# Filling the lower half of the second query operand on ScalarE instead of GpSimd in the steps with two heads per lot

### What does this kernel compute?

```python
xn = ln(x, g_norm)
q = (xn @ Wq).reshape(b, n, HEADS, DIM_HEAD).transpose(0, 2, 1, 3)
kv = xn @ Wkv
k, v = (kv[..., :DIM_HEAD], kv[..., DIM_HEAD:])
...  # null key and value, l2norm of q and k
sim = jnp.einsum('bhid,bjd->bhij', q, k) * SCALE + attn_bias   # causal
attn = jax.nn.softmax(sim, axis=-1)
out = jnp.einsum('bhij,bjd->bhid', attn, v)
x = x + ln(out.transpose(0, 2, 1, 3).reshape(b, n, HEADS * DIM_HEAD) @ Wout, g_out)
```

### Which lines change?

In the 12 steps with two heads per lot, ScalarE writes each group's lower half of `q_ones` straight from PSUM, ahead of its copy into `q_stack`, and GpSimd makes no such copy. In the other steps, and for the very first operands, GpSimd still makes it. TensorE now waits for both operands of a group before the group's first score.

```diff
+def in_pairs(s):
+    return 2 * width(s) <= SEQ
...
                 if m.exists():
-                    for g in range(GROUPS):
+                    for g in range(0 if in_pairs(s) else GROUPS):
                         queries_ones(m, g)
...
                 b, hs = m.c % BATCH, slice(GROUP * g, GROUP * (g + 1))
+                if m.layer is not None and in_pairs(m.c - 1):
+                    act.copy(q_ones[0:DH, b, hs, :].rearrange("p h c -> p (h c)"), misc[g % 2][0:DH, :]
+                             ).then_inc(q_ones_ready, 1)
                 act.copy(q_stack[:, b, hs, :].rearrange("p h c -> p (h c)"), misc[g % 2][:]
                          ).then_inc(q_ready, 1)
...
                     pe.wait_ge(q_ones_ready, step.count(GROUPS, h0 // GROUP + 1))
+                    pe.wait_ge(q_ready, step.count(GROUPS, h0 // GROUP + 1))
```

### Where does the old version spend its time?

How to read it: one execution, slowest core, us unless ns; L and a number is a source line. 1 busy time by engine, 2 the same in 40 slices (tenths; PEclk the granted TensorE clock), 3 DMA queues, 4 the chain that set the end, 5 groups by cost and what they waited for, 6 DMA issues and landing times.

```text
span 688.3 us, 13788 instructions
## 1 busy us (share of the span) xinstructions
PE 620.7 (90%) x4190; PEld 463.0 (67%) x4190; DVE 518.7 (75%) x1767; ACT 466.3 (68%) x1321; POOL 314.9 (46%) x372
## 2 busy tenths in 40 slices
PE   7987966998999999889889999999888989999996
PEld 3556644776776777657667777777655766777774
DVE  3763568777767768788898887877888888787763
ACT  2535544677777787677668668787667867868762
POOL 4232245335324244675666355453766465456200
PEclk9999987999999999999999999999999999999999
DMA  6800406986984100600000000000000000000000
GB/s 164 251 5 1 123 0 160 173 98 178 199 116 179 67 0 5 242 1 1 1 1 1 1 1 1 2 1 2 1 1 6 5 4 2 4 6 2 5 1 8
DMA packets 26920, 34.82 MB, mean 51 GB/s; under 512 B 4816, under 2 KB 15440, under 8 KB 26848
## 3 DMA queue, kind: packets, MB, share of 16 engines
q1 hardware_dynamic: 21424, 25.01, 11.2%
q10 hardware_dynamic: 5424, 8.93, 10.2%
HBM read 25.03 MB, written 8.91 MB: 49 GB/s over the span
## 4 chain that ended last, share of the span: by engine, by line
PE 62%; DVE 15%; issue 11%; ACT 9%; POOL 1%; DMA 1%; ACTq 1%; DVEq 0%; POOLq 0%
PE bank L1200 49%; PE bank L1384 10%; ACT probs L681 3%; DVE probs L1014 3%; PE bank L1426 1%; ACT q_n L653 1%; ACT probs_t L695 1%; DVE o_t L1051 1%; DVE k_split L970 1%; ACT o_t L672 1%; ACT bias L604 1%; DMA m_b<-in_b_t 1%; DVE xn L936 1%; DVE values L960 1%; ACT q_stack L664 1%
## 5 line engine op out<-in xcount | busy, mean ns | idle before, releaser
L681 ACT ACTIVATE probs<-probs,neg_max 128x128 f32<-128x128 f32 (+3 forms) x384 | 215.2, 563 | 84.1 <-DVE neg_max L1014 82.8
L1014 DVE CUSTOM_DVE_ANT_0 probs<-bank,bias,neg_null 128x128 f32<-128x128 f32 (+3 forms) x384 | 202.5, 547 | 91.6 <-PE bank L1200 86.6
L1200 PE MATMUL bank<-keys,q_stack 128*128 128x128 f32 (+3 forms) x384 | 155.6, 417 | 11.6 <-issue 10.4
L695 ACT COPY probs_t<-bank 128x512 f32<-128x512 f32 (+2 forms) x216 | 110.9, 515 | 75.7 <-PE bank L1384 75.2
L1384 PE MATMUL bank<-ident,probs 128*128 128x128 f32 x960 | 153.6, 275 | 1.3 <-ACT probs_t L695 0.9
L1200 PE MATMUL bank<-probs_t,values 128*64 128x256 f32 x960 | 125.5, 391 | 12.2 <-DVE o_t L1051 9.0
L1384 PEld LDWEIGHTS bank<-ident,probs 128*128 128x128 f32 x960 | 116.9, 140 | 18.9 <-issue 1.7
L1200 PE MATMUL bank<-keys,q_ones 128*128 128x128 f32 (+3 forms) x384 | 120.3, 325 | 0.0
L1200 PEld LDWEIGHTS bank<-keys,q_stack 128*128 128x128 f32 x384 | 74.5, 194 | 40.5 <-issue 37.0
L1200 PEld LDWEIGHTS bank<-probs_t,values 128*64 128x64 f32 x960 | 61.3, 137 | 49.5 <-issue 20.4
L1200 PEld LDWEIGHTS bank<-keys,q_ones 128*128 128x128 f32 x384 | 74.3, 193 | 11.3 <-issue 11.3
(11 more groups left out here) (153 smaller groups left out, 903.7 us busy)
## 6 DMA issues: line engine op xcount, KB each, us to landing
rel_bias<-m_bias ACTq DMA_DIRECT2D x2, 4096.0 KB, 46.2
bias<-rel_bias SPq DMA_DIRECT2D x2, 4096.0 KB, 14.1
bias<-in_attn_bias SPq DMA_DIRECT2D x1, 4096.0 KB, 35.0
bias<-in_attn_bias SPq DMA_DIRECT2D x1, 3072.0 KB, 29.9
bias<-in_attn_bias SPq DMA_DIRECT2D x1, 2048.0 KB, 9.6
bias<-in_attn_bias SPq DMA_DIRECT2D x1, 1024.0 KB, 11.3
w_q<-in_w_q SPq DMA_DIRECT2D x1, 1024.0 KB, 5.5
x_res<-in_x SPq DMA_DIRECT2D x2, 256.0 KB, 5.7
```

What stands on the lines that cost most here:

```text
L681: act.activation(probs[:, i % RING, cols], probs[:, i % RING, cols], ACT.Exp, bias=neg_max[:, s % BATCH, h:h + 1], scale=-1.0, accum_out=s ...
L695: act.copy(probs_t[:, i % T_RING, 0:n * w], probs_t_bank[i % 2][:, 0:n * w]).then_inc(copied_scalar, 1)
L1014: dve.tensor_tensor_reduce(probs[:, i % RING, cols], scores_ps[i % 2][:, cols], part[:, h, :], -1.0, neg_null[:, s % BATCH, h:h + 1], ALU. ...
L1200: return pe.matmul(to, stationary, moving, start=start, stop=stop, skip_group_check=True)
```

### How fast was the old version?

| | |
|---|---|
| time, median of 3 runs | 698.44 us (694.92 to 704.04) |
| the profiled execution, its own time | 690.07 us |
| its span | 688.3 us |
| TensorE matmul busy | 620.7 us (90%) |
| VectorE busy | 518.7 us (75%) |
| ScalarE busy | 466.3 us (68%) |
| GpSimd busy | 314.9 us (46%) |
| GpSimd's copies into `q_ones` (line 519) | 96, 56.0 us busy, 611 ns each |
| ScalarE's copies into `q_stack` (line 664) | 96, 51.1 us busy, 582 ns each |
| chain that ended last | TensorE 62%, VectorE 15%, issue 11%, ScalarE 9%, GpSimd 1% |

### What happened to the run time?

Change in run time: +0.61%.

Over 20 runs of each the changed kernel takes 700.40 us and the kernel before 696.27 us, both medians. The ratio is 1.0061, with a 95% interval of 1.0032 to 1.0089: slower by 4.2 us, between 2.2 and 6.2. The profiled execution has a span of 696.4 us. In what follows, medians are of all runs and ratios leave out executions in which the chip was disturbed, so the two can differ by up to 5 us.

What follows compares the result with a forecast made beforehand. At step ends no engine was taken as full; ScalarE held the link between engines. Losses of 8 us (width-128 steps) and 4 us (width-256), less 2 us for VectorE, left 10 us slower: 708 us, range 696 to 717.

Steps and rivals of the forecast that it cites:

- Direction, and mechanism in the later layers: Ends of the 12 two-head steps: a longer ScalarE queue delays the next projection, making the kernel 10 us slower.
- Size of one copy: ScalarE's queue: four added copies, each about as long as those into q_stack (two take 1.07 us), some 2.1 us a step.
- What ScalarE hides: Step ends: ScalarE hides its former idle 0.27 and 0.42 us, so the projection starts about 1.4 us later per width-128 step.
- The halving: Six width-256 steps: TensorE nearer to full and wider next steps halve the loss to 0.7 us each, 4 us together.
- First scores held as long as before: Ahead of a step's first scores: ScalarE's longer queue holds them about as long as TensorE's present waits, 0.81 and 0.39 us.
- The rival that these waits vanish and pay 7 us: First scores released early, all waits on the path, added copies hidden: 7 us less, 691 us; no separate chance given.
- VectorE's relief: VectorE may run faster without GpSimd beside it, where a tiny operation took 0.58 us: 2 us taken off.
- GpSimd has time to spare: GpSimd's queue: the four removed copies, 2.34 us a step, come off an engine said to have time to spare.
- all 12 steps counted alike: Two-head steps of every layer: 1.4 us lost in each of 6 width-128 steps, 0.7 us in each of 6 width-256 steps.

### Why the prediction went wrong: half the sum was missing

**Main cause.** The change made the kernel 0.61% slower (0.32 to 0.89%), 4.2 us, as the sum of two opposite effects. ScalarE's four added copies a step delay the copy of the transposed input, and with it the next step's projections, in the second and third attention layer: with the change there alone the kernel took 1.19% more (0.69 to 1.70%), 8.3 us. In the first layer the change wins: made there alone, it took 0.67% off (0.22 to 1.11%), 4.7 us. There GpSimd's copies were on the path at three of the four step ends: ahead of two tiny operations that VectorE waited for, beside a VectorE operation that took 4.75 us there and 2.53 us without them, and behind the causal mask, where TensorE waited 2.38 us for them.

**Direction, and mechanism in the later layers: right.** The prediction said slower, through ScalarE's queue at the ends of steps. With the lower half filled by nobody in the later layers the cost is gone (0.9977 of the time before, 0.9935 to 1.0018), so it comes from those copies on ScalarE and not from the wait for the first operand.

**Size of one copy: nearly right.** Four added copies a step were put at 2.1 us; the trace shows 0.46 to 0.48 us from one start to the next, 1.9 us.

**What ScalarE hides: off by step kind.** The prediction left 1.4 us in a width-128 step and halved it to 0.7 us in a width-256 step, since TensorE is fuller there. Measured in the second and third layer, at full clock, from one copy of the transposed input to the next: 0.9 and 0.8 us, then 1.5 and 0.7 us. The sum survived by chance: 4.2 us a layer against 3.8 us. The halving had no row behind it. Where a width-256 step is followed by another, TensorE waited 0.77 us at the input transpose for the last copy to free its bank and 0.52 us for the transposed input, and neither comes back.

**First scores held as long as before: right in the later layers, wrong at two ends of the first.** From the start of the queries' transposes to the first scores it was 3.4 us before and 3.3 us after at the end of step 16. But at the ends of steps 1 and 3 the causal mask made GpSimd's copies late. TensorE idled 2.78 and 2.38 us there, not the 0.81 and 0.39 us that the prediction counted six times each, and the scores came 2.0 us earlier after the change (5.4 to 3.3 us and 5.3 to 3.3 us). The rival that these waits vanish and pay 7 us did not happen as a whole: TensorE's idle time before scores fell by 10.5 us, half of it at these two ends, but in the later layers it waited elsewhere.

**VectorE's relief, put at 2 us over all steps: there once, and large.** In the later layers its operations did get shorter (0.58 to 0.15, 0.76 to 0.34 and 0.68 to 0.33 us at one step end), but it then idles 0.77 and 1.73 us for TensorE. With GpSimd still making as many copies beside it, into a place that nobody reads, the times from one input copy to the next stayed within 0.1 us; that gave all the slowness back at the ends of width-256 steps and a part of it at those of width-128 steps. At the end of step 1, in the first layer, one VectorE operation took 4.75 us beside GpSimd's copies and a multiply, and 2.53 us after the change. ScalarE's exponentials waited for VectorE there, and the copy of the transposed input stood behind them. So about 2 us did come off, but in one step, and through one long operation rather than a tiny one in each.

**The step that failed: "GpSimd has time to spare", with all 12 steps counted alike.** GpSimd was busy 46% of the time on average, but that says nothing of what waits for it at one place. By the sum the first layer should have lost 3.5 us (2 x 1.4 + 2 x 0.7, less a third of the 2 us for VectorE); it won 4.7. Its four step ends, from the start of the queries' transposes to the copy of the transposed input, went from 10.87 to 8.46, from 10.97 to 8.75, from 6.11 to 7.55 and from 8.03 to 7.17 us: 4.05 us less together. Only the third lost as the later layers do. In step 0 the lengths of the null key came after the four copies; VectorE stood 2.51 us for them, and TensorE's projection idled 4.53 us. With only the lengths moved ahead of the copies, all still on GpSimd, the kernel took 0.9941 of the time (0.9899 to 0.9983), 4.1 us less, and the stretch around this step end shrank from 30.29 to 27.16 us. That shows GpSimd's queue to be on the path there. It is not the change's own win at this place, since that order also parts VectorE's next operation from GpSimd's multiply (2.35 us before, 0.60 us with the lengths first, 2.38 us in the changed kernel). GpSimd keeps its order here: the lengths start at 86.19 us, as the last copy ends (85.06 + 1.17 = 86.23 us). The Trainium skill, "TensorE: Matmul & The Clock Gate", in the table of figures ahead of its first section, lists GpSimd's queue as strictly first in, first out, and the trace agrees with that.

**What stays open.** How the 4.7 us of the first layer divide between its step ends is read from traces; no run changes the end of step 1 or of step 3 alone. Putting the copies of steps 1 and 3 ahead of the mask, and the lengths first, gave 0.9966 (0.9917 to 1.0015): that shortened the end of step 1 by 2.7 us, but lengthened that of step 3 by 0.7 us, since the mask came late in exchange. Why the end between two width-256 steps loses 1.5 us and the one before a width-384 step 0.7 us was not tried, nor whether VectorE's whole relief at the ends of the later width-128 steps is worth anything.

### What carries over to other kernels?

Before work is moved off an engine that looks idle, follow its queue, not its share: list what stands behind that work in the same queue, once per program too, what runs beside it, and who waits for it. A change that repeats 12 times need not act alike 12 times: add up the steps by what surrounds them. Here a win needed no move of work at all: two operations put ahead in GpSimd's order took 4.1 us off (1.2 to 7.1), where moving the copies cost 4.2 us (2.2 to 6.2).

### What did the runs show of the hardware?

A VectorE operation can take as long as the GpSimd operations beside it. Reading two SBUF inputs of 128 x 128, it took 0.34 us with GpSimd idle (at 293.36 us of the kernel after), 0.76 us beside GpSimd's copies (at 295.99 us of the kernel before), and 4.75 us where four copies and a multiply followed each other. One of 128 x 64 took 0.28 us beside a GpSimd operation on 128 x 1, 0.60 us beside a copy, and 2.35 us beside a multiply of 2.33 us that started 0.06 us earlier. The Trainium skill, "SBUF — State Buffer", section "SBUF: two separate sides", says that a VectorE operation with two SBUF inputs and a GpSimd operation that reads SBUF exclude each other for a whole instruction, and that the loser is blocked; the traces agree with it in the long durations. In the case of 4.75 us five GpSimd instructions ran, one after the other, before VectorE's one ended.

On ScalarE a copy from PSUM of 64 partitions takes as long as one of 128: 584 ns each on average, with 512 columns. Half the data saved nothing.
